# Depthwise stage: half of the Toeplitz weights held on chip, and one buffer in alternating layout for the converted values

**Trace summary.** One profiled execution on the slowest core, in us unless ns is written; L12 is line 12 of the kernel. 1 busy time (PEld: TensorE's weight loads), 2 busy tenths in 40 slices (PEclk: granted clock), 3 DMA queues, 4 the chain that ended last, 5 costly groups with the idle time before them and its releaser, 6 DMA issues. The chain is left out here.

```text
span 4971.8 us, 107498 instructions
## 1 busy us (share of the span) xinstructions
PE 4518.9 (91%) x35750; PEld 3363.9 (68%) x35750; DVE 3425.0 (69%) x10052; ACT 2805.4 (56%) x6302; POOL 2637.7 (53%) x2043
## 2 busy tenths in 40 slices
PE   6999999999999998858999989997859979999996
PEld 5777777777777776526777757775424438988995
DVE  7888888888888887614666656665259964555555
ACT  0888888888888887013333333333326643555555
POOL 0999999999999998002333313332025530222222
PEclk8999999999999999968999989998879989999997
DMA  7222222222222222984222122222859889999995
GB/s 303 66 74 74 74 75 76 74 74 74 75 76 74 75 74 62 378 304 154 68 68 68 61 89 69 68 69 74 330 199 280 275 261 325 332 328 331 334 338 148
DMA packets 826466, 789.30 MB, mean 159 GB/s; under 512 B 62741, under 2 KB 702740, under 8 KB 817367
## 3 DMA queue, kind: packets, MB, share of 16 engines
q1 hardware_dynamic: 803307, 740.64, 47.5%
q10 hardware_dynamic: 18813, 28.40, 1.6%
q0 software_dynamic: 3808, 13.47, 0.7%
HBM read 574.59 MB, written 207.68 MB: 157 GB/s over the span
## 5 line engine op out<-in xcount | busy, mean ns | idle before, releaser
L309 POOL TENSOR_TENSOR at_bias<-at_tri,at_mask 128x1024 f32<-128x1024 f32 x512 | 1216.4, 2376 | 25.5 <-DMA at_mask<-in_L_conv_mask_bias_dram 10.7
L427 ACT ACTIVATE at_probs<-at_neg_s,at_neg_max 128x256 f32<-128x256 f32 x2048 | 871.0, 505 | 0.7 <-DVE at_neg_max L478 0.7
L478 DVE CUSTOM_DVE_ANT_0 at_neg_s<-at_p_s,at_bias 128x256 f32<-128x256 f32 x2048 | 759.9, 418 | 7.6 <-PE at_p_s L350 2.9
L301 POOL TENSOR_TENSOR at_paired_t<-at_probs_t 128x512 f32<-128x512 f32 x512 | 657.0, 1283 | 9.7 <-ACT at_probs_t L419 5.6
L361 PE MATMUL at_p_t<-all_ident,at_probs 128*128 128x128 f32 x4096 | 628.2, 276 | 0.6 <-DVE at_probs_t L486 0.4
L946 ACT ACTIVATE ml_h<-ml_p,l_b 128x512 f32<-128x512 f32 x384 | 263.9, 687 | 555.6 <-PE ml_p L905 555.6
L1797 PE MATMUL dw_p_conv<-dw_xw,dw_wts 128*128 128x128 f32 x4096 | 512.5, 278 | 68.1 <-issue 46.1
L361 PEld LDWEIGHTS at_p_t<-all_ident,at_probs 128*128 128x128 f32 x4096 | 476.0, 141 | 131.7 <-issue 104.2
L1965 POOL TENSOR_TENSOR dw_xr<-dw_xr,all_b_plain 128x512 f32<-128x512 f32 x128 | 198.1, 1548 | 674.4 <-DMA dw_xr<-x3t 674.4
L1047 POOL TENSOR_TENSOR ml_x2t<-ml_z,ml_xb 128x512 f32<-128x512 f32 x128 | 163.4, 1277 | 735.4 <-DVE ml_z L1013 735.4
L1797 PEld LDWEIGHTS dw_p_conv<-dw_xw,dw_wts 128*128 128x128 f32 x4096 | 483.9, 192 | 85.8 <-issue 84.8
(11 more groups left out here) (225 smaller groups left out, 8921.9 us busy)
## 6 DMA issues: line engine op xcount, KB each, us to landing
dw_wts<-patch_w SPq DMA_DIRECT2D x256, 512.0 KB, 7.3
dw_xw<-planes SPq DMA_DIRECT2D x128, 528.0 KB, 6.0
sp_xs<-x SPq DMA_DIRECT2D x128, 512.0 KB, 8.9
planes<-pw_plane SPq DMA_DIRECT2D x128, 264.0 KB, 3.2
in_xs<-in_x_dram SPq DMA_DIRECT2D x32, 1024.0 KB, 7.7
at_xs<-in_x_dram SPq DMA_DIRECT2D x256, 128.0 KB, 2.5
at_kvs<-in_L_conv_kv_x_dram SPq DMA_DIRECT2D x256, 128.0 KB, 2.7
at_mask<-in_L_conv_mask_bias_dram SPq DMA_DIRECT2D x256, 128.0 KB, 3.3
```

The lines of the kernel that those rows point to most:

```text
L301: pool.tensor_tensor(paired_t[:, n % 2, part], probs_t[:, n % 3, part, 0], probs_t[:, n % 3, part, 1], ALU.add).then_inc(paired, 1)
L309: pool.tensor_tensor(bias[:, n % 2, part], tri[:, part], mask[:, n % 4].unsqueeze(1).broadcast_to((128, 4, COLS)), ALU.add).then_inc(maske ...
L427: e = act.activation(probs[:, h, qh, :], neg_s[:, n % 2, h, qh, :], ACT.Exp, bias=neg_max[:, n % 2, i:i + 1], scale=-1.0)
L478: t = dve.tensor_tensor_reduce(neg_s[:, n % 2, h, qh, :], p_s[h][:, qh, :], bias[:, n % 2, i, :], -1.0, 3.0e38, ALU.add, ALU.min, neg_max[ ...
```

**Old kernel.**

- device time, median of 3: 4975.86 us
- span of the profiled execution: 4971.8 us
- TensorE matmul busy, whole span: 4518.9 us (91%)
- convolution matmuls `dw_p_conv`, L1797: 512.5 us busy
- weight loads `dw_wts<-patch_w`: 256 issues of 512.0 KB, 7.3 us to landing
- window loads `dw_xw<-planes`: 128 issues of 528.0 KB, 6.0 us to landing
- copies to `raw` in the stage: VectorE 685 ns, ScalarE 586 ns: once each per unit

**Reference program.**

```python
def layer3(x, A, B, gate_A, gate_B, W_out, b_out, T=8):   # x: 1 x 256 x 256 x 128
    # each kernel is 128 x 7 x 7, one per channel, applied circularly (by FFT)
    g_A = sigmoid(conv(x, gate_A))
    g_B = sigmoid(conv(x, gate_B))
    a_t = A_at_the_origin * g_A          # not zero only in the 7x7 cells at the origin
    b_t = conv(x, B) * g_B
    log_z, log_c = -softplus(-a_t), -softplus(a_t)
    log_v = log_z + log(softplus(b_t) + 1e-6)
    h = exp(scan of 8 equal steps in log space)
    return h @ W_out + b_out
```

**Modification.**

- The matrices of half of the channels (the even groups of 4) are written to `kept`, 64 KB per partition, where they stay until the depthwise stage; the others go to `tw`, now 64 KB, and to a `patch_w` of half the size. The order of channels in `kt` is permuted so that each copy writes one half of the channels of both kernels.
- In the depthwise stage even groups take their weights from `kept`; `wts` keeps its four slots, one for each pair of groups.
- `raw` holds one block. In even blocks its layout is channel, then patch, in odd blocks patch, then channel, so that unit k of a block frees exactly the places that pair k of the next block fills. TensorE's lead falls from 34 to 32 groups.
- On TensorE both convolution groups of a unit stand ahead of the projection. On VectorE the copy stands ahead of the gating, on ScalarE it is the last of a unit.
- The small buffers of the stage share one tensor `room`, which also serves the products at the origin.

```diff
-            pe.wait_ge(k_read, 1)
+            pe.wait_ge(k_read, 2)
...
-            for f in range(2):
-                done = copy(tw[:, half, :, f * SPOTS + spot:f * SPOTS + spot + 2].rearrange("p c s -> p s c"),
-                            p_w[n % 4][:, :, f, :])
+            for i, part in enumerate((kept, tw)):
+                done = copy(part[:, half].rearrange("p c (f s) -> p f s c", f=2)[:, :, spot:spot + 2],
+                            p_w[n % 4][:, :, :, i * CH // 2:(i + 1) * CH // 2].rearrange("p s f c -> p f s c"))
...
-    lead = groups + 2
+    lead = groups
+    octets = CH // 8
...
-        raw = m.sb("raw", [128, 2, CH, BLOCK_PY * PX])
+        raw = m.sb("raw", [128, CH, BLOCK_PY * PX])
...
-            def load_weights(g):
-                if g >= 4:
-                    sp.wait_ge(conved, g - 3)
-                sp.dma_start(wts[:, g % 4], patch_w[g % groups]).then_inc(w_loaded[g % 4], 16)
+            def load_weights(k):
+                if k >= 4:
+                    sp.wait_ge(conved, 2 * k - 6)
+                sp.dma_start(wts[:, k % 4], patch_w[k % octets]).then_inc(w_loaded[k % 4], 16)
...
                 for j in range(4):
                     for side in range(2):
-                        mm = pe.matmul(p_conv[g % 2][:, j, :], wts[:, g % 4, side, j, :],
+                        weights = wts[:, k % 4, side, j, :] if g % 2 else kept[:, side, k % octets * 4 + j, :]
+                        mm = pe.matmul(p_conv[g % 2][:, j, :], weights,
                                        xw[:, k % 3, :, g % 2 * 4 + j, side:side + PX], start=side == 0, stop=side == 1)
...
                 for i in range(PATCH):
-                    mm = pe.transpose(p_turn[u % 2][:, i, :],
-                                      raw[:, u // units % 2, :, u % units * PATCH + i], ident[:, :])
+                    patch = u % units * PATCH + i
+                    cells = raw[:, patch, :] if u // units % 2 else raw[:, :, patch]
+                    mm = pe.transpose(p_turn[u % 2][:, i, :], cells, ident[:, :])
...
                 if g < streamed:
                     conv(g)
+                    conv(g + 1)
                 if 0 <= u - 6 < total:
                     project(u - 6)
-                if g < streamed:
-                    conv(g + 1)
...
         def copy_raw(eng, g, copy, copied):
-            b = g // groups
+            b, k = g // groups, g % groups // 2
             eng.wait_ge(conved, g + 1)
-            if g % groups < 2 and b >= 2:
-                eng.wait_ge(turned, units * (b - 1))
-            copy(raw[:, b % 2, g % groups * 4:g % groups * 4 + 4, :], p_conv[g % 2][:, :, :]).then_inc(copied, 1)
+            if b >= 1:
+                eng.wait_ge(turned, units * (b - 1) + k + 1)
+            c = g % groups * 4
+            if b % 2:
+                done = copy(raw[:, :, c:c + 4], p_conv[g % 2][:, :, :].rearrange("p c a -> p a c"))
+            else:
+                done = copy(raw[:, c:c + 4, :], p_conv[g % 2][:, :, :])
+            done.then_inc(copied, 1)
...
                 if 2 <= u < total + 2:
                     softplus(u - 2)
-                if u < total:
-                    gated(u)
                 if lead + 2 * u < streamed:
                     copy_raw(dve, lead + 2 * u, dve.tensor_copy, even_copied)
                 if u < total:
+                    gated(u)
                     magnitude(u)
...
-    patch_w = scratch("patch_w", [CH // 4, 128, 2, 4, 2 * SPOTS])
+    patch_w = scratch("patch_w", [CH // 8, 128, 2, 4, 2 * SPOTS])
...
+        kept = m.sb("kept", [128, 2, CH // 2, 2 * SPOTS])
+        with nc.sbuf_tensor("tw", [128, 2, CH // 2, 2 * SPOTS], FP32) as tw:
```

More of the change, by code:

```diff
@@ L1093, in row_taps_and_patch_weights @@
 def row_taps_and_patch_weights(nc, x2, w1, scale, shift, taps_d, b_kernel, gate_kernel, selector, w_out, b_out, ident,
-                               tw, taps, ksum, w_plain, b_plain):
+                               kept, tw, taps, ksum, w_plain, b_plain):
     groups, wide = 4, 4 * BANK
@@ L1228, in _ @@
             dve.wait_ge(k_turned, 1)
-            dve.tensor_copy(kt[:, :, :], p_t).then_inc(k_read, 1)
+            for i in range(2):
+                dve.tensor_copy(kt[:, :, i * CH // 2:(i + 1) * CH // 2].rearrange("p f (k j) -> p f k j", j=4),
+                                p_t.rearrange("p f (k i j) -> p f k i j", i=2, j=4)[:, :, :, i]).then_inc(k_read, 1)
             dve.tensor_reduce(ksum, taps[:, :, :], mybir.AxisListType.X, ALU.add).then_inc(step, 1)
@@ L1637, in origin_pieces, with depthwise_layer @@
     return span, columns, lines
-def depthwise_layer(nc, x3t, planes, patch_w, ksum, scale, shift, w_plain, b_plain, ident, out,
+def depthwise_layer(nc, x3t, planes, kept, patch_w, ksum, scale, shift, w_plain, b_plain, ident, out,
                     a_kernel, gate_a_kernel, taps, w_out, b_out):
@@ L1661, in depthwise_layer @@
         f_shift = m.sb("f_shift", [128, 2])
-        gate = m.sb("gate", [128, 2, PATCH, SPOTS])
-        bt = m.sb("bt", [128, 3, PATCH, SPOTS])
-        soft = m.sb("soft", [128, 2, PATCH, SPOTS])
         hid = m.sb("hid", [128, 2, SPOTS, PX])
-        xr = m.sb("xr", [128, 4, 4, CH])
-        outs = m.sb("outs", [128, 4, 4, CH])
+        room = m.sb("room", [128, 15, BANK])
+        gate, bt, soft = (room[:, a:z].rearrange("p n (a s) -> p n a s", s=SPOTS) for a, z in ((0, 2), (2, 5), (5, 7)))
+        xr, outs = (room[:, a:z].rearrange("p n (a c) -> p n a c", c=CH) for a, z in ((7, 11), (11, 15)))
         p_conv = [m.ps(f"p_conv{i}", [128, 4, BLOCK_PY * PX]) for i in range(2)]
@@ L1701, in depthwise_layer @@
         og_w, og_bias, og_res = og(CH), og(CH, KTAPS), og(CH, KTAPS)
-        products = raw[:, 1, CH // 2:, :].rearrange("p c s -> p (c s)")
+        products = room[:, :, :].rearrange("p n k -> p (n k)")
         og_cleared, og_cells, og_rest, og_stored = (m.sem(n) for n in ("og_cleared", "og_cells", "og_rest", "og_stored"))
@@ L1756, in store_origin @@
                              og_final[left + i * (HALO + 1):left + (i + n) * (HALO + 1), :]).then_inc(og_stored, 16)
-            for k in range(3):
+            for k in range(lead // 2):
                 load_windows(k)
[L1760 to L1765, removed]
+                load_weights(k)
             for u in range(total + 10):
@@ L1769, in _ @@
                     load_windows(k)
-                    load_weights(2 * k)
-                    load_weights(2 * k + 1)
+                    load_weights(k)
                 if 0 <= u - 6 < total:
@@ L1791, in conv @@
                     pe.wait_ge(x_loaded[k % 3], 16 * (k // 3 + 1))
-                pe.wait_ge(w_loaded[g % 4], 16 * (g // 4 + 1))
+                if g % 2:
+                    pe.wait_ge(w_loaded[k % 4], 16 * (k // 4 + 1))
                 if g >= 2:
@@ L1837, in _ @@
                     turn_origin()
-                if g == 30:
+                if g == 29:
                     project_origin()
@@ L1930, in origin_series @@
                 apply(og_soft, og_soft, ACT.Ln, bias=1.0, signal=og_series_ready)
-            for g in range(1, lead - 1, 2):
+            for g in range(1, lead, 2):
                 copy_odd(g)
@@ L1938, in _ @@
             for u in range(total + 2):
-                g = lead - 1 + 2 * u
+                g = lead + 1 + 2 * u
                 if u < total:
@@ L1945, in _ @@
                     gate_second(u)
-                if g < streamed:
-                    copy_odd(g)
                 if 2 <= u:
@@ L1951, in _ @@
                     gate_third(u)
+                if g < streamed:
+                    copy_odd(g)
         @block.gpsimd
@@ L2094, in _ @@
                     origin_hidden()
-                if g == 32:
+                if g == 30:
                     origin_final()
@@ L2157, in build @@
         b_plain = m.sb("b_plain", [128, CH])
-        with nc.sbuf_tensor("tw", [128, 2, CH, 2 * SPOTS], FP32) as tw:
+        kept = m.sb("kept", [128, 2, CH // 2, 2 * SPOTS])
+        with nc.sbuf_tensor("tw", [128, 2, CH // 2, 2 * SPOTS], FP32) as tw:
             row_taps_and_patch_weights(nc, x2, c_w1, scale, shift, taps_d, b_kernel, gate_b, selector, w_out, b_out, ident,
-                                       tw, taps, ksum[:, :], w_plain[:, :], b_plain[:, :])
+                                       kept, tw, taps, ksum[:, :], w_plain[:, :], b_plain[:, :])
             one_channel_part(nc, taps_d, c_w1, c_b1, convs, tau, tw, patch_w)
@@ L2164, in build @@
             coefficients("l3", stats)
-        depthwise_layer(nc, x3t, planes, patch_w, ksum, scale, shift, w_plain[:, :], b_plain[:, :], ident, out,
+        depthwise_layer(nc, x3t, planes, kept, patch_w, ksum, scale, shift, w_plain[:, :], b_plain[:, :], ident, out,
                         a_kernel, gate_a, taps, w_out, b_out)
```

**Outcome.** New time over old: 0.9764, so faster.

The changed kernel takes 4866.41 us (median of 4 executions, 4856.59 to 4870.61) against 4980.22 us in the same job: a ratio of 0.9764, 95% interval 0.9751 to 0.9778, some 114 us less. The forecast was 4875 us, 4840 to 4910. The profiled execution's span is 4868.7 us against 4971.8, 103.1 us less.

What follows compares the result with a forecast made beforehand. The prediction saw full DMA engines and a nearly busy TensorE close together in the depthwise stage, its even convolution waiting for weights. Terms of 50 + 20 + 8 + 22 = 100 us saved gave 4875 us, range 4840 to 4910.

Steps and rivals of the forecast that it cites:

- The even convolution waits for weights; less traffic makes TensorE the limit.: Depthwise unit: without 512 KB of its 2,064 KB, transfers need about 4.8 us, less than TensorE's 5.85.
- the longer life of a slot: Depthwise stage: a slot of weights lasts four pairs of groups, not two; no separate time was given.
- At most 58 us from the idle time, I expect 50.: Depthwise stage, 112 units: removing TensorE's 0.52 us idle per unit gives at most 58 us; 50 expected, a few waits staying.
- The contiguous turns save 20 us.: Odd depthwise blocks: turns reading contiguous patches take 1.01 us, not 1.33; 64 of them save 20 us.
- The lead gives about 8 us.: Depthwise stage's lead: bound by the same loads, it should give about 8 us.
- 22 us back from the halved store.: Where matrices are stored: VectorE's waits stand behind the 16 MB store; halving it gives 22 us, all on the path.
- 0 us on the copies in transposed layout.: Transposed-layout copies may be slower, but VectorE has 42% and ScalarE 46% of time free; 0 us.
- the slower kernel that was feared: Depthwise units: TensorE waits 1.6 us for a copy in each, giving 5075 us; chance of a slower kernel 0.03.
- The sum: Whole kernel: 50 + 20 + 8 + 22 = 100 us saved.

**Why the prediction was right, and where its terms were off.**

The main cause: before the change the time of a unit in the depthwise stage was set by its 2,064 KB of transfers, and the change takes 512 KB of them away, after which TensorE's own work sets it. A streamed unit here is one beside which TensorE also convolves for the next block, 112 of the 128. With a second load of 512 KB for each pair of groups put back into the changed kernel, and waited for, the 112 streamed units took 702.9 us, as before the change (701.9); without it they take 613.1. The kernel took 4965.2 us with that load and 4866.4 without it. The depthwise stage as a whole gave 101 us (88.8 in the streamed units, 11.5 in the lead, 0.7 in the end) of the 103 by which the two profiled executions differ.

- **"The even convolution waits for weights; less traffic makes TensorE the limit."** Right in that transfers set the unit before and TensorE after: TensorE went from 487.62 to 529.67 busy us of 530. That it was the weights, and not the windows loaded beside them, that came last is named by the profile in 8 waits (2.5 us) of those 530 us only; for 53 waits (37.7 us) it names no cause. The prediction named both the traffic and the longer life of a slot. Nearly all is the traffic: with two slots in place of four, and the traffic of the change, the streamed units took 617.0 us, 4 more.
- **"At most 58 us from the idle time, I expect 50."** The mechanism was right and the term too small: it measured 74 us, as 88.8 less some 14.5 that the turns gave. The step that failed is the bound. It took TensorE's idle time, 8.16 of 100 us, as all that could be won, and 5.85 us as TensorE's own work in a unit. Back to back that work is 5.65 us with strided turns. A record's tail overlaps the next instruction by 0.16 us when nothing waits, and is counted as busy when something does; a convolution after a wait also took 0.07 us more until the next matmul (1.86 for 1.79). That is some 0.2 us a unit. Over the streamed units TensorE's busy time fell from 648.3 to 612.8 us, 21 us more than the turns gave, and these 21 with the 53.5 us in which it was idle are the 74. The column beside it was the better one: the weight loads (PEld) were busy 89.59 of 100 us, and 10.4% of 702 us are 73 us. The Trainium skill says this in "Trainium Kernel Development and Optimization", section "Performance Expectations": matmul busy time is a poor measure of how near a kernel is to its limit, because matmuls are pipelined, and the busy share of the weight loads is a good one. This case's trace agrees, with 73 us by PEld, 58 by PE and 74 measured.
- Another cause of the difference between 58 and 74 us would be the new order of TensorE's work. With projection and odd convolution in their old places the streamed units of the changed kernel took 619.7 us, 6.5 more, mostly one wait of 0.78 us for a copy at each block's start. So the order is worth some 6 us, less than the 16.
- **"The contiguous turns save 20 us."** Right for each unit, somewhat high in number. A turn fell from 1.33 to 1.04 us (forecast 1.01). Blocks with contiguous patches take 85.5 to 85.6 us in the changed kernel, the others 90.3 to 90.8 (the first block apart, whose first six units have no projection), which is 0.30 us a unit. But of the 64 units counted 16 belong to the last block, which streams nothing and is not bound by TensorE; 48 units give 14.5 us. The gain also hangs on the first one: the same layout alone in the kernel before gave 4979.5 us against 4974.8 in the same job, no change (ratio 1.0006, 0.9987 to 1.0025).
- **"The lead gives about 8 us."** It gave 11.5. With the second load put back the lead took 87.5 us, so 7.0 us are the traffic and 4.5 something else, perhaps that the lead is two groups shorter; that was not tried alone.
- **"22 us back from the halved store."** This term was twice too large: the stage gave 11.0. I took both waits of VectorE to be behind the whole store and made its bytes into time. The wait for the taps didn't move, 21.70 us before and 21.44 after. The store is on one DMA queue and the taps on another, and both move at once; in 10 us soon after the store's start the store got 2.99 MB through and the taps 0.81, after the change 2.97 and 0.83. The 8.4 MB that are left of the store last about as long as the taps' 2.4 MB beside them, so the half that is gone was never in the taps' way, only in that of the later load, whose wait fell from 21.30 to 10.27 us. With the store held back until the taps had landed they cost 8.15 us of waiting and the later load 23.50, in the same 62 us. The Trainium skill has the sharing in "DMA: Bandwidth & Descriptors", section "Queues, rings and completion order": each DMA engine goes round the queues that have work, a packet at a time. The trace agrees in that both queues moved bytes in the same 10 us, 1460 and 792 packets; what sets the two shares no run shows.
- **"0 us on the copies in transposed layout."** Right. On VectorE such a copy took 674 ns, the straight one 678. TensorE waited 0.3 us for a copy in 530, so the slower kernel that was feared, with one such wait in each unit and 5075 us, did not come.
- **The sum.** Forecast 100 us; the medians differ by 114, the profiled executions by 103: 74 from the waits, 14.5 from the turns, 11.5 from the lead, 11.0 from the store's stage and 0.7 from the end, less 8.0 and 0.9 in two stages that the forecast left alone. The 8.0 are a fall of the granted clock in that one execution (below). The misses, 24 us too little on the waits, 11 too much on the store and some 5 on the turns, partly cancelled; that the total was closer than its parts is luck. The profiled execution of the kernel before was some 6 us faster than that kernel's median and that of the changed kernel 4 us slower than its own, hence 103 and not 114.

**What to carry to other kernels.**

When two limits lie close together, take the slack of the one from the start-to-start times of its instructions back to back, or from the weight loads' column, not from the matmuls' busy share: that one understates what removing a wait gives. What shortens the work of an engine that waits counts only once its wait is gone: here the shorter turn was worth nothing before the transfers were cut, and 0.30 us a unit after. And before bytes are made into time on a path, look which transfers move at the same time as the one that is waited for: what moves later can be removed without moving it.

**What the runs showed of the hardware that I had not expected.**

- The granted clock of the stage that builds the matrices is not fixed. In the kernel before it is 0.96 from 3480 to 3580 us; in the run with two slots of weights in place of four it was 0.50 throughout, and the stage ended 77 us later. In the changed kernel's profiled execution it fell already between 3560 and 3570 us, in the windows view 0.83 and then 0.50, where it is 1.00 and then 0.86 before the change:

```profile
3560.00:3570.00 10.00, 9.47 (x45) 4.79 (x38) 2.15 (x5) 4.46 (x9) 0.00 (x0) 0.83 0.63 238
3570.00:3580.00 10.00, 10.00 (x31) 4.44 (x31) 1.97 (x4) 4.68 (x9) 0.00 (x0) 0.50 0.10 21
```

  That is the 8.0 us by which this stage is longer in the table of stages. In the changed kernel with TensorE's old order, with the store held back and with the second load, whose building stage is the same, the next stage began at 3583.2, 3583.3 and 3583.1 us again, so the change does not always bring it about. What decides between the two courses was not tried.
- A DMA share above 1 is found in both kernels, 1.08 at 332 GB/s where transfers set the time and 1.03 at 290 GB/s where they don't.
- The identity transposes pay for strided input in their weight loads: these take 255 ns with strided patches in the kernel before and 141 with contiguous ones in the kernel before with the new layout alone. The rows of the two, in the same 530 us (busy us, mean ns):

```profile
L1808 PEld LDWEIGHTS dw_p_turn<-all_ident,dw_raw 128*128 128x128 f32 x662 | 103.8, 255 | 0.0
L1808 PEld LDWEIGHTS dw_p_turn<-all_ident,dw_raw 128*128 128x128 f32 x656 | 74.3, 141 | 0.0
```
